# A conv, attention and mixture kernel: one more input buffer, forms reloaded in two parts, fewer granules stored

### What does this kernel compute?

```python
def reference(inputs, conv_w, wq, wk, wv, wo, proj_w, up_w, down_w, fc1_w, fc2_w, expert_w, ...):
    # x: 2 x 4096 x 4096 f32
    def attn(x):
        x = conv_general_dilated(x, conv_w, (1,), 'SAME') + conv_b     # 3 taps, 4096 -> 3072
        q, k, v = jnp.split(x, 3, axis=-1)                             # blocks of 128 positions
        qh, kh, vh = q @ wq + bq, k @ wk + bk, v @ wv + bv             # 16 heads of 64
        p = softmax(where(causal, (qh * scale) @ kh.T, -1e9))
        return ((p @ vh) @ wo + bo) @ proj_w + proj_b                  # 1024 -> 4096
    def ffn(h):
        w = top_k(h @ gate_w, 2)[0]
        shared = (relu(h @ up_w) ** 2) @ down_w                        # 4096 -> 8192 -> 4096
        routed = ((h @ fc1_w) @ expert_w * w.sum(-1, keepdims=True)) @ fc2_w
        return _layernorm(shared + routed, ln_gamma, ln_beta)
    x = x + _layernorm(attn(_layernorm(x)))
    return x + _layernorm(ffn(_layernorm(x)))
```

### What does the change do?

The prologue's input tiles rotate through four buffers in place of three; the fourth lies where slots 4 to 7 of the convolution's weights lie, so the loads of slots from the fifth on wait until eight tiles (`NTILE - 1`) are normalised. Of the forms for down's first pass, chunks 18 to 22 and 32 to 36 are reloaded within the last pair of up, the rest after it. KEPT shrinks from 42 granules (seven in each of blocks 1 to 6) to 24 (four in each); the 18 others are read as f32 in both passes. The first part of `utail` (what the tail reads of u) is loaded after granule 4 of the last block, ahead of two output stores, and no longer after granule 10 and behind them. Two semaphores become one.

```diff
--- before.py
+++ after.py
@@ -39,8 +39,8 @@
 
 R_FORMS = (3840, 118528)
 R_CFM = 69376
-RA_XIN = (69376, 85760, 184064)
-XBUF = (0, 1, 2, 0, 1, 2, 0, 1, 0)
+RA_XIN = (69376, 85760, 184064, 167680)
+XBUF = (0, 1, 2, 3, 0, 1, 2, 3, 0)
 RA_T1S = (102144, 110336)
 R_CONVSL = 151296
 N_CONVSL = 8
@@ -127,7 +127,7 @@
 E_DOWN = 176
 E_END = E_DOWN + 16 * NGR
 CVT_PRE = tuple((f, gr) for f in range(FB) for gr in range(NGR) if f in (0, 7) or gr % 5 in (0, 1, 3) or gr == 2)
-KEPT = tuple((f, gr) for f in range(1, 7) for gr in range(NGR) if (f, gr) not in CVT_PRE)
+KEPT = tuple((f, gr) for f in range(1, 7) for gr in (7, 9, 12, 17))
 CVT = CVT_PRE + KEPT
 FC1_HEAD = ((0, 0), (1, 0), (0, 1), (1, 1))
 GF = 7
@@ -188,9 +188,9 @@
 
 SEMS = (
     "cst", "cstv", "vch", "ach", "ones",
-    "ax0", "ax1", "ax2", "av", "ar", "an", "atr", "atc",
+    "ax0", "ax1", "ax2", "ax3", "av", "ar", "an", "atr", "atc",
     "cw0", "cw1", "cw2", "cw3", "cw4", "cw5", "cw6", "cw7", "cp", "csc", "cwv", "ccb", "cbs", "cev", "bvl",
-    "wq", "wk", "wk2", "wv", "wo",
+    "wq", "wk", "wv", "wo",
     "fm", "fa", "fv",
     "sc", "mx8", "ex", "tr", "pt", "rl", "om", "nm", "ot", "oe",
     "pw0", "pw1", "pw2", "pw3", "pw4", "pw5", "pw6", "pw7", "pbr",
@@ -464,8 +464,8 @@
 
     def sp_program(sy):
         for t in range(NTILE):
-            if t >= 3:
-                sy.wait_ge(sem["an"], t - 2 if t < 8 else 7)
+            if t >= 4:
+                sy.wait_ge(sem["an"], t - 3)
             r0 = 4 * TQ * t
             rows = 128 if t < NTILE - 1 else T + 4 - r0
             sy.dma_start(xin[XBUF[t]][0:rows], dxp[r0 : r0 + rows]).then_inc(sem[f"ax{XBUF[t]}"], 16)
@@ -493,9 +493,20 @@
             sy.wait_ge(sem["exv"], n + 1)
             sy.dma_start(dmoe[:, m, h * 512 : (h + 1) * 512], mst[n % 4]).then_inc(stg[n % 4], 16)
         for j in range(GU):
+            if j == GU - 1:
+                sy.wait_ge(sem["sm"], 7 * (GALL - 1) + 1)
+                sy.wait_ge(sem["he"], 16 * (j - NSTAY))
+                sy.wait_ge(sem["hf"], 16 * (j - NSTAY))
+                sy.dma_start(dfm[:, 18:23, 0:1024].rearrange("p k (w c) -> p k w c", w=2),
+                             dhup0[:, 18 - NSTAY : 23 - NSTAY]).then_inc(fl[0], 16)
             if j >= NSTAY:
                 sy.wait_ge(sem["eu"], 4 * j + 1)
                 sy.dma_start(dhup0[:, j - NSTAY, 1], h21).then_inc(sem["hf"], 16)
+            if j == GU - 1:
+                sy.wait_ge(sem["sm"], 7 * (GALL - 1) + 3)
+                for w in range(2):
+                    sy.dma_start(dfm[:, 32:37, w * 512 : w * 512 + 512],
+                                 dmoe[:, 8 * w : 8 * w + 5, 0:512]).then_inc(fl[3], 16)
             sy.wait_ge(sem["eu"], 4 * j + 2)
             sy.dma_start(dhup1[:, j, 0], h12).then_inc(sem["hc"], 16)
             sy.wait_ge(sem["eu"], 4 * j + 3)
@@ -503,17 +514,19 @@
             if j >= NSTAY:
                 sy.wait_ge(sem["eu"], 4 * j + 4)
                 sy.dma_start(dhup0[:, j - NSTAY, 0], h11).then_inc(sem["he"], 16)
-            if j == GU - 2:
+            if j == GU - 3:
                 for i in range(4):
                     sy.wait_ge(stg[i], 128)
         sy.wait_ge(sem["sm"], 7 * GALL)
         sy.wait_ge(sem["he"], 16 * (32 - NSTAY))
         sy.wait_ge(sem["hf"], 16 * (32 - NSTAY))
-        for i, (k0, k1) in enumerate(((18, 24), (24, 28), (28, 32))):
+        for i, (k0, k1) in ((1, (23, 28)), (2, (28, 32))):
             sy.dma_start(dfm[:, k0:k1, 0:1024].rearrange("p k (w c) -> p k w c", w=2),
                          dhup0[:, k0 - NSTAY : k1 - NSTAY]).then_inc(fl[i], 16)
+        sy.wait_ge(fl[3], 32)
         for w in range(2):
-            sy.dma_start(dfm[:, 32:40, w * 512 : w * 512 + 512], dmoe[:, 8 * w : 8 * w + 8, 0:512]).then_inc(fl[3], 16)
+            sy.dma_start(dfm[:, 37:40, w * 512 : w * 512 + 512],
+                         dmoe[:, 8 * w + 5 : 8 * w + 8, 0:512]).then_inc(fl[3], 16)
         for i, (f, gr) in enumerate(KEPT):
             g = E_DOWN + f * NGR + gr
             if i >= 3:
@@ -525,7 +538,7 @@
         for q in range(8):
             granule_done(sy, 7 * NGR + 2 * q + 1)
             if q >= 4:
-                sy.wait_ge(fl[q % 4], 16 * (3 if q == 7 else 2))
+                sy.wait_ge(fl[q % 4], 16 * (5 if q == 7 else 2))
             sy.dma_start(dfm[:, 4 * q : 4 * q + 4, 0:1024].rearrange("p k (w c) -> p k w c", w=2),
                          dhup1[:, 4 * q : 4 * q + 4]).then_inc(fl[q % 4], 16)
         granule_done(sy, 8 * NGR - 1)
@@ -556,11 +569,12 @@
                 for w in range(2):
                     sy.dma_start(gbf[fb % 2][:, w], dgb[w : w + 1, fb * 512 : fb * 512 + 512].broadcast_to([128, 512])
                                  ).then_inc(fg[fb % 2], 16)
+        granule_done(sy, 15 * NGR + 4)
+        sy.wait_ge(sem["us"], 16 * 14)
+        sy.dma_start(utail[:, 0:6], dus[1][:, 0:6].rearrange("p f (t c) -> p f t c", t=4)).then_inc(sem["ut"], 16)
         store_half(14)
         store_half(15)
         granule_done(sy, 15 * NGR + 10)
-        sy.wait_ge(sem["us"], 16 * 14)
-        sy.dma_start(utail[:, 0:6], dus[1][:, 0:6].rearrange("p f (t c) -> p f t c", t=4)).then_inc(sem["ut"], 16)
         sy.dma_start(x2f[0], dx2sp[4]).then_inc(x2l[0], 16)
         sy.wait_ge(sem["us"], 16 * 15)
         sy.dma_start(utail[:, 6], dus[1][:, 6].rearrange("p (t c) -> p t c", t=4)).then_inc(sem["ut"], 16)
@@ -596,9 +610,11 @@
         for n in range(3 * NPH):
             p, i = n // 3, n % 3
             if n == 0:
-                po.wait_ge(sem["ax1"], 48)
+                po.wait_ge(sem["ax3"], 32)
             if n == 3:
-                po.wait_ge(sem["ax0"], 64)
+                po.wait_ge(sem["ax0"], 48)
+            if n == 4:
+                po.wait_ge(sem["an"], NTILE - 1)
             if n >= N_CONVSL:
                 q, j = (n - N_CONVSL) // 3, (n - N_CONVSL) % 3
                 po.wait_ge(sem["cwv"], NF * q + (4, 6, 4)[j])
@@ -612,7 +628,7 @@
         po.wait_ge(sem["cp"], NF * (NPH - 2) + 1)
         po.dma_start(wk3[:, 0:4], dwk.rearrange("k p c -> p k c")[:, 0:4]).then_inc(sem["wk"], 16)
         po.wait_ge(sem["cp"], NF * (NPH - 1) + 1)
-        po.dma_start(wk3[:, 4:8], dwk.rearrange("k p c -> p k c")[:, 4:8]).then_inc(sem["wk2"], 16)
+        po.dma_start(wk3[:, 4:8], dwk.rearrange("k p c -> p k c")[:, 4:8]).then_inc(sem["wk"], 16)
         po.wait_ge(sem["cp"], NF * (NPH - 1) + 2)
         po.dma_start(wq_sb.rearrange("p (k c) -> p k c", k=WDC), dwq.rearrange("k p c -> p k c")).then_inc(
             sem["wq"], 16)
@@ -905,8 +921,7 @@
                 it.then_inc(sem["cp"], 1)
         te.wait_ge(sem["cstv"], 2)
         te.wait_ge(sem["ones"], 2)
-        te.wait_ge(sem["wk"], 16)
-        te.wait_ge(sem["wk2"], 16)
+        te.wait_ge(sem["wk"], 32)
         for u in range(8):
             pe_unit(te, u)
         te.wait_ge(sem["wq"], 16)
@@ -1893,19 +1908,19 @@
                     ve.wait_ge(sem["eu"], 72)
                     ve.wait_ge(sem["he"], 16 * (32 - NSTAY))
                     ve.wait_ge(sem["hf"], 16 * (32 - NSTAY))
-                elif q < 12:
+                elif q < 11:
                     ve.wait_ge(fl[0], 16)
                 elif q < 14:
                     ve.wait_ge(fl[1], 16)
                 elif q < 16:
                     ve.wait_ge(fl[2], 16)
                 else:
-                    ve.wait_ge(fl[3], 32)
+                    ve.wait_ge(fl[3], 64)
                 build_forms(0, q)
             if (f == 7 and gr >= 12) or (f == 8 and gr < 12):
                 q = gr - 12 if f == 7 else 8 + gr
                 if q < 16:
-                    ve.wait_ge(fl[(q // 2) % 4], 16 * (2 + q // 8 + (1 if (q // 2) % 4 == 3 else 0)))
+                    ve.wait_ge(fl[(q // 2) % 4], 16 * (2 + q // 8 + (3 if (q // 2) % 4 == 3 else 0)))
                 else:
                     ve.wait_ge(fl[0], 80)
                 build_forms(1, q)
```

### What does the profiler show before the change?

One profiled execution on the slowest core, in us unless ns is written; L12 is line 12 of the kernel. 1 busy time (PEld: TensorE's weight loads), 2 busy tenths in 40 slices (PEclk: granted clock), 3 DMA queues, 4 the chain that ended last, 5 costly groups with the idle time before them and its releaser, 6 DMA issues.

```text
span 3152.4 us, 56065 instructions; the slowest of 8 cores (3123.1 to 3152.4 us)
## 1 busy us (share of the span) xinstructions
PE 2959.7 (94%) x21030; PEld 2007.0 (64%) x21030; DVE 2038.0 (65%) x3202; ACT 1088.5 (35%) x1763; POOL 413.3 (13%) x780
## 2 busy tenths in 40 slices
PE   3799999999898999999999999989999999999992
PEld 3688888744344444444444444478888888888881
DVE  7788888734466431444554444467667698888877
ACT  4677787554461100222232223201211112222313
POOL 0111111200000111111111111111111111111110
PEclk7899999999998999999999999999999999999995
DMA  7899999999896789788888999789999986988884
GB/s 224 137 160 160 159 157 163 146 127 159 216 247 115 127 135 158 133 142 136 145 149 139 146 151 152 142 248 222 236 239 245 221 287 195 249 231 258 246 257 190
DMA packets 163349, 579.23 MB, mean 184 GB/s; under 512 B 19425, under 2 KB 45825, under 8 KB 155394
## 3 DMA queue, kind: packets, MB, share of 16 engines
q0 software_dynamic: 101760, 414.34, 70.9%
q1 hardware_dynamic: 53258, 149.03, 14.6%
q10 hardware_dynamic: 8064, 12.28, 2.2%
HBM read 764.41 MB, written 141.57 MB: 287 GB/s over the span
## 4 chain that ended last, share of the span: by engine, by line
PE 79%; DMA 12%; DVE 5%; issue 2%; ACT 1%; SPq 0%; DVEq 0%; ACTq 0%; POOL 0%; POOLq 0%
PE ps L802 29%; PE ps L1041 22%; PE ps L903 16%; PE ps L968 3%; DMA pool<-downw 3%; PE ps L1012 2%; DMA pool<-xpad 2%; DMA pool<-downbf 1%; DMA pool<-projw 1%; PE ps L734 1%; DMA downbf<-pool 1%; DMA moesp<-pool 1%; DMA pool<-moesp 1%; PE ps L791 1%; PE ps L722 1%
## 5 line engine op out<-in xcount | busy, mean ns | idle before, releaser
L1041 PE MATMUL ps<-pool 128*128 128x256 bf16 x8960 | 990.2, 274 | 37.3 <-DVE pool L1740 37.3
L1041 PEld LDWEIGHTS ps<-pool 128*128 128x128 bf16 x8960 | 877.7, 98 | 149.8 <-issue 44.8
L802 PE MATMUL ps<-pool 128*128 128x512 bf16 x4368 | 943.8, 379 | 1.1 <-DVE pool L1611 0.8
L802 PEld LDWEIGHTS ps<-pool 128*128 128x128 bf16 x4368 | 427.2, 98 | 516.7 <-issue 2.8
L903 PE MATMUL ps<-pool 128*128 128x256 bf16 x4608 | 504.8, 273 | 0.9 <-ACT pool L1103 0.9
L903 PEld LDWEIGHTS ps<-pool 128*128 128x128 bf16 x4608 | 451.6, 98 | 54.0 <-issue 1.0
L1734 DVE TENSOR_TENSOR pool<-pool 128x1024 bf16<-128x1024 bf16 x320 | 220.1, 688 | 111.8 <-PE ps L1041 90.5
L1245 ACT ACTIVATE pool<-ps 128x512 f32<-128x512 f32 x156 | 92.9, 597 | 540.1 <-PE ps L802 378.0
L1740 DVE TENSOR_TENSOR pool<-pool 128x1024 bf16<-128x1024 bf16 x320 | 218.8, 684 | 79.6 <-DMA downbf<-pool 79.3
L684 POOL DMA_DIRECT2D pool<-downbf x278 | 146.7, 528 | 740.4 <-PE ps L1041 683.0
L1250 ACT ACTIVATE ps<-ps 128x512 f32<-128x512 f32 x128 | 74.5, 582 | 292.3 <-DVE ps L1656 122.3
(11 more groups left out here) (234 smaller groups left out, 2931.3 us busy)
## 6 DMA issues: line engine op xcount, KB each, us to landing
pool<-downbf POOLq DMA_DIRECT2D x278, 512.0 KB, 8.2
pool<-wconv POOLq DMA_DIRECT2D x144, 512.0 KB, 10.7
pool<-upw POOLq DMA_DIRECT2D x128, 512.0 KB, 11.5
downbf<-downw POOLq DMA_DIRECT2D x118, 512.0 KB, 12.9
pool<-xpad SPq DMA_DIRECT2D x16, 2048.0 KB, 11.2
pool<-downw POOLq DMA_DIRECT2D x42, 512.0 KB, 15.4
downbf<-pool SPq DMA_DIRECT2D x42, 512.0 KB, 9.9
pool<-fc1w POOLq DMA_DIRECT2D x32, 512.0 KB, 10.2
```

What stands on the lines that cost most here:

```text
L802: it = te.matmul(pbf[pair_bank(j, i)], w[:, k * 128 : (k + 1) * 128], x[:, k * 512 : (k + 1) * 512], start=(k == 0), stop=(k == 15))
L1041: it = te.matmul(pbf[down_bank(f, i)][:, p * 256 : (p + 1) * 256], dfm7[:, 2 * gr + a, fi, p * 128 : (p + 1) * 128], b[:, a, bi], start=(g ...
```

### How long did it take before?

| | |
|---|---|
| time, median of 3 runs | 3152.02 us (3151.38 to 3445.52) |
| the profiled execution's own time | 3154.09 us |
| its span, slowest core | 3152.4 us (cores: 3123.1 to 3152.4) |
| PE busy | 2959.7 us (94%) |
| DVE busy | 2038.0 us (65%) |
| ACT busy | 1088.5 us (35%) |
| DMA, mean | 184 GB/s, 579.23 MB |
| first matmul of the convolution (L903) on the chain | 107.28 us |
| PE's waits in down (L1041) for the third weight sum (L1740) | 37.3 us, 29 times |

### What happened to the run time?

New time over old: 0.9952, so close to no change.

The changed kernel took 3141.14 us in the median of ten runs (3129.76 to 3631.25), the kernel before 3151.7 us in ten (3147.31 to 3679.19). The ratio is 0.9952, with a 95% interval of 0.9942 to 0.9962: 0.0048 x 3151.7 = 15 us faster. So the gain is on the cores' mean too, and not on the slowest alone.

The account below looks back on a forecast made before the run. TensorE was taken to set the time nearly everywhere, with the change acting at four places where it waits. Terms of -11, -8, -8, +3 and -3 us made 27 us less: 3125 us, 3102 to 3148 us 8 times in 10.

Parts of the forecast that it names:

- the input buffer: Prologue: a fourth buffer issues loads one tile earlier, five tiles each 1.5 to 2.5 us cheaper, about -11 us.
- the early reload of down's first forms: Between up and down: reloading 10 of 22 chunks during the last pair takes most of 11 us of waits, -8 us.
- Four stored granules in place of seven: Down's passes: 18 of 42 stores go, -8 us in the first; 18 granules read as f32 in the second, +3 us.
- the ring of six: Second pass: six load slots were to hide most of the longer f32 loads, leaving +3 us.
- The earlier load of u for the tail: Last block of down: eases the last granules, where TensorE waits 6.2 us, -3 us.
- The strongest way to the other side: Second pass: 18 f32 loads each 2.5 us too late, 45 us lost against 30 gained, 3167 us; no chance given.

### Why the time fell by half of what was forecast

The kernel was forecast at 3125 us (3102 to 3148), 27 us faster, within 2% with a chance of 0.93. It took 3141.14 us, 15 us faster. The sum had five terms. Four had the right sign; the fifth and largest, the input buffer, brought nothing.

**The main cause of the gain: the early reload of down's first forms.** The forecast gave it 8 us. It gave 13: block 0 of down fell from 75.4 to 62.1 us on the mean of the cores. With this part alone put back to the old place, block 0 took 74.1 us against 61.4 to 61.9 in three kernels with the early reload on the same chip, and the kernel 0.9997 of the time before (interval 0.9973 to 1.0021). On the mean over the cores it took 3123.6 us, against 3126.5 before and 3110 to 3112 with the early reload, so that some 13 of about 16 us were lost. The term was too small since it was read off the idle time alone: TensorE idled 10.7 us in block 0, but the block was 75.4 - 61.1 = 14.3 us long beyond an undisturbed one. The remaining 3.6 us are matmuls at a lower granted clock after the idle time (0.91 between 2060 and 2120 us before, 1.00 after): behind waits of 4.7 and 6.2 us it fell from 2.4 to 1.2 GHz, and a matmul took up to 417 ns for 273. The forecast expected to keep a few of the waits; hardly any stayed, 0.6 us on the mean.

**The step that failed: the fourth input buffer was to save 11 us, and saved none.** The forecast took the alternation of one load and VectorE's statistics, 18.8 us for two tiles, for what sets the end of the prologue, and a fourth buffer for what would end it: five tiles each 1.5 to 2.5 us cheaper. VectorE did run the tiles back to back, at 7.7 us each. What was not seen is a transfer that the same four queued loads delay. TensorE's first transpose waits for nine small constants on ScalarE's queue. They landed at 26 to 28 us beside three tiles and at 39 to 40 us beside four, VectorE's second normalisation then waited for its scale, which ScalarE computes only after it has copied the first transposes (11.65 us on one core, so that it began at 43.51 us in place of 31.44 us), and the convolution started at 102.4 us in place of 103.7 and ended at 609.7 in place of 608.7. Put back alone to three buffers, the kernel lost nothing: 0.9943 of the time before (0.9927 to 0.9959), with the convolution's end at 607.6 us against 607.2 in two kernels with four on that chip. With the four buffers kept and only the fourth tile's load held until the constants were there, the convolution started at 92.1 and ended at 597.6 us, 10 us earlier, which is about what the forecast had claimed. So VectorE's chain became as much shorter as was claimed, and its start was moved by as much. The row that told of it, the transposes' wait of 27.3 us for `bk`, was on the page; it ended before VectorE's chain needed the transposes, by little, and so looked like a thing off the path.

That the claimed size came out with the load held is in good part luck, since it came from another place. The 18.8 us were of the slowest core and of its slowest pair of tiles (its next two took 15.8 us). On the mean over the cores, the steps from the third tile's statistics to the eighth's took 41.4 us with three buffers and 39.9 with four, 1.5 us less for all five. The other 9.0 us lay between the eighth and the ninth tile: 16.7 us with three buffers, as the ninth is loaded only when the seventh is normalised, and 7.7 with four. On the kernel before's slowest core that load was issued at 79.43 us and VectorE started on the tile at 89.14 us. No run changes the ninth tile's buffer alone.

How the constants come to be so late shows in the packets of one core. In the kernel before, in the first 10 us, the queue of the tiles (q1) moved 147 packets and the constants' queue (q10) 131, in the second 199 and 203. That is one small packet for each large one, though the large ones are 15 KB and more, and the constants' 1,296 packets make up 0.22 MB only. From 20 to 30 us, in which the third tile landed, q10 moved 962. With four tiles queued, and a fifth at 26.5 us, it moved 307 from 20 to 30 us, and the 653 that were left from 30 to 40:

```profile
q1 hardware_dynamic: 209, 3.10, 95.2%
q10 hardware_dynamic: 307, 0.08, 3.3%
```

(the changed kernel, 20 to 30 us; packets, MB, share of 16 engines). The Trainium skill, page "DMA: Bandwidth & Descriptors", section "Queues, rings and completion order", has each DMA engine go round-robin between the queues it has work for, at the granularity of packets; the near-equal counts of the two queues agree with that. By it a queue of many tiny packets advances at the pace of the large packets beside it, for as long as those last.

**Four stored granules in place of seven: -8 us in the first pass and +3 in the second were forecast.** The profiles gave -6.8 us in blocks 1 to 6 and +6.0 in blocks 9 to 14, on the mean over the cores. The first size is near, though it was set as half of the slowest core's loss, and there the whole loss went (14.0 us in blocks 1 to 6, and none after); the second was half of what it should have been. TensorE's 330.00 busy of 330.00 us in the second pass had been read as room for longer loads. The rows that bound it were beside it: VectorE busy 293.70 us and the DMA engines 0.85; and the stretch that was read began behind block 9, which already took 62.8 us for 61.1 and takes 65.3 now. The step that failed here is that the ring of six would hide the longer loads. The slack went less to the f32 loads themselves than to the bf16 ones, whose median landing rose from 6.8 to 9.1 us; VectorE waited 40.2 us for them on the slowest core, and 9.2 us for the f32 ones. With seven stored again on another chip, the first pass lost 3.6 us and the second won 2.2 to 2.8, and the time was 0.9948 of before (0.9928 to 0.9967), beside the changed kernel's 0.9958 (0.9934 to 0.9982). On the mean over the cores that kernel took 3109.9 to 3111.5 us, and one with four stored and three buffers 3110.1 to 3112.0. So this part moved a loss from one pass to the other and gave nothing that can be seen on the whole. The longer landings do belong to it: with seven stored again the bf16 loads landed in 6.3 to 6.9 us on the eight cores, as before the change, and with four in 7.9 to 9.2. How the f32 loads cause that is open. A queue behind them can't be all of it, since the output stores, in another queue, went from between 5.7 and 6.6 us to between 8.3 and 9.4 us as well, while the busy share of the DMA engines rose from between 0.83 and 0.86 to between 0.87 and 0.92.

**The earlier load of u for the tail: 3 us were forecast.** Block 15 fell by 5.1 us; with the load alone put back on another chip, the block took 68.4 against 61.7 us, of which 1.8 us came back in the wait ahead of the tail, and the kernel took 3128 us against 3123.84. The mechanism was right and the term small, since only the 6.2 us of idle time of one core was taken.

Put together, from down's start on: forecast -8 - 8 + 3 - 3 = -16, measured -13.3 - 6.8 + 6.0 - 5.1 = -19.2 us. That these two are near is luck in part: three of the four terms were set too small, and they are of both signs. Ahead of it: forecast -11, measured +2.9. The convolution's end is 1.0 us of the latter. The remaining 1.9 us arose between it and down's start in one profile each of kernels that are the same there but for the last pair; no run isolates them.

The strongest way to the other side, f32 loads too late by 2.5 us each in the second pass and 45 us lost, had the right place and direction, at an eighth of the size (6.0 us).

### What carries over to other kernels?

Before more loads are queued at a kernel's start, list what else is on the wire then, and what waits for it: a constant of 4 KB on another queue can come last of all. Holding the surplus load behind the constants cost two lines here and brought the convolution forward by 10 us.

Before a loop's pace is priced, look for its exceptions: of the 10.5 us that a fourth buffer could give here, 9.0 lay in one tile whose wait differs from the others'.

Where TensorE waits in a stretch, price the part by the length of the stretch against an undisturbed one of the same work (75.4 against 61.1 us), not by the idle time (10.7 us): the clock takes its share as well.

A store that is dropped is a longer load later. Look at the engine that runs ahead in that later stage, what its loads take now, and how many slots it has, before a TensorE that is busy all the time is taken for slack.

### What did the runs show of the hardware that was not expected?

Two queues with one small and one large packet size shared the DMA engines by packets: in the kernel before, 147 to 131 and 199 to 203 packets in the first two stretches of 10 us, at 2.24 to 0.03 MB and 2.90 to 0.07 MB. The 4 KB of the constant `bk` took 20.9 us from issue to landing beside three tiles of 2 MB and 34.1 us beside four.

With three input buffers the cores fell into two groups, in both kernels that had them: the convolution started at 99.6 to 101.9 us on some and at 104.8 to 107.3 us on the others. With four, and the constants late, all were within 100.6 to 103.5 us. In both kernels each pair of neighbouring cores (0 and 1, 2 and 3, and so on) had one core in either group, not always the same one. What puts a core in its group is not shown.
